# Edge walk of a graph layer with a mixture of experts: the group of padding left out, and the loop moved by five groups

**Profile.** How to read it: one execution, slowest core, us unless ns; L and a number is a source line. 1 busy time by engine, 2 the same in 40 slices (tenths; PEclk the granted TensorE clock), 3 DMA queues, 4 the chain that set the end, 5 groups by cost and what they waited for, 6 DMA issues and landing times.

```text
span 2096.8 us, 54613 instructions
## 1 busy us (share of the span) xinstructions
PE 1847.6 (88%) x13356; PEld 1564.7 (75%) x13357; DVE 1571.8 (75%) x4260; ACT 766.6 (37%) x1600; POOL 1505.7 (72%) x1577
## 2 busy tenths in 40 slices
PE   0036999999999999999999999999989999899899
PEld 0004788888888888878878878778778788778778
DVE  8787787878778777777777777777667767667666
ACT  6754333333333333333333333333323333333334
POOL 7367777777777777777777777777777777777750
PEclk9987999999999999999999999999999999999999
DMA  8865555544445445444444444444444444444430
GB/s 307 298 168 151 146 146 147 144 141 147 140 140 145 141 138 149 140 143 138 138 140 138 138 140 135 135 140 138 137 134 137 138 130 135 136 132 131 133 108 16
DMA packets 211691, 302.81 MB, mean 144 GB/s; under 512 B 90040, under 2 KB 157648, under 8 KB 211664
## 3 DMA queue, kind: packets, MB, share of 16 engines
q0 software_dynamic: 75264, 205.62, 33.7%
q1 hardware_dynamic: 116288, 66.48, 11.1%
q10 hardware_dynamic: 20112, 30.41, 4.2%
HBM read 263.31 MB, written 39.06 MB: 144 GB/s over the span
## 4 chain that ended last, share of the span: by engine, by line
POOL 51%; PE 23%; issue 18%; DVE 3%; DMA 3%; POOLq 1%; ACT 1%; DVEq 0%; SPq 0%; ACTq 0%
POOL arena L405 46%; PE sums L868 6%; POOL raw L405 5%; PE ps_h_even L900 4%; PE ps_h_odd L900 4%; PE ps_y_odd L916 4%; PE ps_y_even L916 4%; DMA arena<-in_x 2%; PE ps_t L942 1%; DVE stats L478 1%; DMA feature_table<-arena 1%; POOLq L390 1%; PE ps_t L952 1%; DVE arena L529 0%; DVE stats L510 0%
## 5 line engine op out<-in xcount | busy, mean ns | idle before, releaser
L405 POOL DMA_INDIRECT arena<-feature_table,idx x1372 | 1311.7, 956 | 459.9 <-issue 415.2
L868 PE MATMUL sums<-arena,onehot 128*128 128x512 f16 x1708 | 441.3, 388 | 110.9 <-DMA arena<-feature_table,idx 52.4
L598 DVE SCALAR_TENSOR_TENSOR onehot<-node_wide,tile_base,dst_f 128x512 f32 x491 | 359.0, 748 | 106.9 <-issue 60.4
L1114 ACT ACTIVATE ps_h_even<-ps_h_even,b_sb 128x256 f32<-128x256 f32 x400 | 162.5, 444 | 534.3 <-PE ps_h_even L900 534.3
L868 PEld LDWEIGHTS sums<-arena,onehot 128*128 x1708 | 157.5, 98 | 267.0 <-issue 153.3
L1114 ACT ACTIVATE ps_h_odd<-ps_h_odd,b_sb 128x256 f32<-128x256 f32 x400 | 162.3, 445 | 519.4 <-PE ps_h_odd L900 516.9
L707 DVE TENSOR_TENSOR hid_lo<-ps_h_odd,hid_hi 128x512 fp32r<-128x512 f32 x200 | 138.1, 690 | 119.0 <-ACT hid_hi L1119 117.3
L707 DVE TENSOR_TENSOR hid_lo<-ps_h_even,hid_hi 128x512 fp32r<-128x512 f32 x200 | 137.5, 688 | 102.0 <-ACT hid_hi L1119 99.9
L900 PE MATMUL ps_h_even<-tok_hi,w_hi 128*128 128x256 f32 x800 | 193.2, 323 | 7.6 <-issue 5.9
L900 PE MATMUL ps_h_odd<-tok_hi,w_hi 128*128 128x256 f32 x800 | 190.3, 319 | 1.0 <-issue 1.0
L723 DVE SCALAR_TENSOR_TENSOR base_acc<-ps_y_even,comb,base_acc 128x256 f32<-128x256 f32 x402 | 174.7, 476 | 11.0 <-DVE comb_parts L701 10.8
(11 more groups left out here) (145 smaller groups left out, 3589.5 us busy)
## 6 DMA issues: line engine op xcount, KB each, us to landing
arena<-feature_table,idx POOLq DMA_INDIRECT x1372
out<-acc_out ACTq DMA_DIRECT2D x51, 256.0 KB
arena<-in_x SPq DMA_DIRECT2D x14, 896.0 KB, 7.9
feature_table<-arena ACTq DMA_DIRECT2D x14, 896.0 KB, 7.6
edge_sums<-staged SPq DMA_DIRECT2D x98, 128.0 KB
self_rows<-feature_table SPq DMA_DIRECT2D x49, 256.0 KB
agg<-edge_sums SPq DMA_DIRECT2D x49, 256.0 KB
x<-in_x SPq DMA_DIRECT2D x49, 256.0 KB
```

The costliest lines, as they stand in the source:

```text
L405: pool.indirect_dma_start(into, None, table, bass.IndirectOffsetOnAxis(ap=idx[:, c:c + 1], axis=0)).then_inc(row_in[u], 16)
L598: v.scalar_tensor_tensor(onehot[:, bass.ds(at, CHUNKS * P)].rearrange("p (c n) -> p c n", n=P), node_wide[:, 0:P].unsqueeze(1).to_broadcas ...
L868: mm = pe.matmul(sums[:, bass.ds(b, 2 * D)], onehot[:, bass.ds(a + j * P, P)], row, start=(first and j == 0), stop=False, skip_group_check ...
L1114: g = act.activation(ps_h[e & 1][:, f * P2:(f + 1) * P2], ps_h[e & 1][:, f * P2:(f + 1) * P2], ACT.Gelu, bias=b1_sb[:, e * HALVES + f:e * ...
```

**Old kernel.**

| | before |
|---|---|
| time, median of 3 (us) | 2096.19 (2094.48 to 2096.41) |
| the profiled execution's own time (us) | 2098.65 |
| its span (us) | 2096.8 |
| PE busy | 1847.6 (88%) |
| DVE busy | 1571.8 (75%) |
| POOL busy | 1505.7 (72%) |
| chain that ended last, by engine | POOL 51%; PE 23%; issue 18% |
| gathers from the table, into arena and into raw | 1372 + 148 |

**Reference program.**

```python
# x: 12500 x 256, src and dst: 200000 edges sorted by dst (dst = 12500 * uniform ** 2)
feat = layernorm(x)
agg = segment_sum(feat[src], dst, 12500)
x = x + relu((agg + feat) @ weight1)
tokens = layernorm(x)
probs = softmax(tokens @ router_w.T)         # 8 experts, the best 2, weights made to sum to 1
out = tokens
for e in range(8):
    out = out + combine[:, e:e + 1] * (gelu(tokens @ w1[e] + b1[e]) @ w2[e] + b2[e])
x = x + out
```

**Patch.** Group 0 is neither gathered nor walked. Groups 1 to 4 are walked ahead of the loop, and 48 passes of the loop go from a round's slot 5 to the next round's slot 4, each with a unit beside it if its pair is summed. The walks of groups 389, 390 and 391 stand within parts 0 and 1 of the 49th unit: TensorE walks the last one behind the output product of part 1 and ahead of that unit's transposes of the sums. The waits for the rows held in SBUF and for the split weights now stand ahead of the walk of group 5; they stood ahead of group 7 and of group 8.

```diff
@@ -56,6 +56,8 @@
 RAW_BATCHES = RAW_GROUPS * CHUNKS // RAW_TILES
 assert RAW_BATCHES * RAW_TILES == RAW_GROUPS * CHUNKS and RAW_BATCHES == SLOTS
 ROW_SLOTS = SLOTS - 1
+PAD_GROUPS, FIRST_SLOT = (GROUPS * GROUP - EDGES) // GROUP, 5
+assert 0 < PAD_GROUPS < FIRST_SLOT < SLOTS
 assert ITERS == RAW_GROUPS * RAW_EVERY + 1 and RAW_EVERY == 4
 PREFETCH = 5
 MAXES = 2 * D
@@ -239,6 +241,14 @@
             engine.reg_mov(into, ((it * (RAW_EVERY - 1) + (RAW_EVERY - 1)) >> 2) + RAW_GROUPS)
             engine.reg_alu(into, into, it + 1, ALU.max)
 
+        def round_order(it):
+
+            return [(it + (FIRST_SLOT + k) // SLOTS, (FIRST_SLOT + k) % SLOTS) for k in range(SLOTS)]
+
+        def fills(it, u):
+
+            return it + 1 if u >= PAD_GROUPS else it
+
         def wait_table(engine):
 
             for k in range(T_BUFFERS):
@@ -281,7 +291,8 @@
                          ).then_inc(raw_idx_in, 16)
             over_batches(sp, load_x)
             for u in range(SLOTS):
-                sp.dma_start(idx[:, u * CHUNKS:(u + 1) * CHUNKS], src[u]).then_inc(idx_in[u], 16)
+                sp.dma_start(idx[:, u * CHUNKS:(u + 1) * CHUNKS],
+                             src[u if u >= PAD_GROUPS else SLOTS + u]).then_inc(idx_in[u], 16)
             for buf, ap in ((group_max_i, group_max), (dst_i, dst),
                             (router_raw[:, :].rearrange("p (k e) -> p k e", k=HALVES),
                              router_t.rearrange("(k p) e -> p k e", p=P)),
@@ -345,29 +356,42 @@
             sp.reg_mov(tile, 0)
             sp.reg_mov(unit, 0)
             sp.reg_mov(summed, 0)
-            with sp.Fori(0, ITERS) as it:
-                load_ends(it)
+            def serve(it, u, landed):
+
+                if u == SLOTS - 1:
+                    lone_wait(idx_in[u], (it + 1) * 16)
+                sp.wait_ge(row_in[u], landed * (16 * CHUNKS))
+                sp.dma_start(idx[:, u * CHUNKS:(u + 1) * CHUNKS],
+                             src[(it + 1) * SLOTS + u]).then_inc(idx_in[u], 16)
+                store_sums(u)
+
+            load_ends(0)
+            for u in range(PAD_GROUPS, FIRST_SLOT):
+                serve(0, u, fills(0, u))
+            with sp.Fori(0, ITERS - 1) as it:
                 last_slot_rows(sp, last_rows, it)
                 sp.reg_mov(limit, pairs_ready())
                 with sp.If(sp.snap(unit) < sp.snap(limit)):
                     next_unit()
-                for u in range(SLOTS):
-
-                    if u == SLOTS - 1:
-                        lone_wait(idx_in[u], (it + 1) * 16)
-                    landed = it + 1 if u < SLOTS - 1 else sp.snap(last_rows, min_val=RAW_GROUPS, max_val=ITERS)
-                    sp.wait_ge(row_in[u], landed * (16 * CHUNKS))
-                    sp.dma_start(idx[:, u * CHUNKS:(u + 1) * CHUNKS],
-                                 src[(it + 1) * SLOTS + u]).then_inc(idx_in[u], 16)
-                    store_sums(u)
-                    if u == PREFETCH:
+                for k, (r, u) in enumerate(round_order(it)):
+                    if u == 0:
+                        load_ends(r)
+                    serve(r, u, fills(r, u) if u < SLOTS - 1 else sp.snap(
+                        last_rows, min_val=RAW_GROUPS, max_val=ITERS))
+                    if k == PREFETCH:
                         sp.reg_mov(limit, pairs_ready())
                         with sp.If(sp.snap(unit) < sp.snap(limit)):
                             sums_ahead()
+            m = sp.snap(unit, min_val=0, max_val=PAIRS - 1)
+            load_x1(m, PAIRS - 1 - m)
+            for u in range(FIRST_SLOT, SLOTS):
+                serve(ITERS - 1, u, ITERS)
+            sums_ahead()
+            sp.reg_add(unit, unit, 1)
             with sp.While(lambda: sp.snap(unit) < PAIRS):
                 next_unit()
             for u in range(SLOTS):
-                sp.wait_ge(idx_in[u], (ITERS + 1) * 16)
+                sp.wait_ge(idx_in[u], fills(ITERS, u) * 16)
 
 
         @block.gpsimd
@@ -397,7 +421,7 @@
             wait_table(pool)
 
             def gather(it, u):
-                lone_wait(idx_in[u], (it + 1) * 16)
+                lone_wait(idx_in[u], fills(it, u) * 16)
                 for j in range(CHUNKS):
                     c = u * CHUNKS + j
                     at = RAW_GROUPS * raw_cols + j * 2 * D
@@ -411,7 +435,7 @@
                     pool.wait_ge(slot_free[u], it)
                     gather(it, u)
 
-            for u in range(ROW_SLOTS):
+            for u in range(PAD_GROUPS, ROW_SLOTS):
                 gather(0, u)
             with pool.Fori(0, RAW_GROUPS) as q:
                 for r in range(1, RAW_EVERY):
@@ -796,7 +820,7 @@
             v.reg_mov(unit, 0)
             v.reg_mov(used, 0)
             load_ends(0)
-            prepare(0, 0)
+            prepare(PAD_GROUPS, PAD_GROUPS)
             for u in range(SLOTS):
                 if u + 1 < RAW_BATCHES:
                     raw_moments(u + 1)
@@ -805,22 +829,31 @@
                 if u > 0:
                     raw_low(u - 1)
                     low_weights(u - 1)
-                walk(0, u)
+                if PAD_GROUPS <= u < FIRST_SLOT:
+                    walk(0, u)
             raw_low(RAW_BATCHES - 1)
             low_weights(SLOTS - 1)
-            with nc.Fori(1, ITERS, engines=[v.engine], head_slot={v.engine: 0}) as it:
+            v.wait_ge(w_lo, SLOTS)
+            with nc.Fori(0, ITERS - 1, engines=[v.engine], head_slot={v.engine: 0}) as it:
                 v.reg_mov(limit, tile_value() >> 1)
                 with v.If(v.snap(unit) < v.snap(limit)):
                     m = unit_value()
-                    for u in range(SLOTS):
-                        walk(it, u)
-                        part(m, u)
+                    for k, (r, u) in enumerate(round_order(it)):
+                        walk(r, u)
+                        part(m, k)
                     v.reg_add(unit, unit, 1)
                 with v.Else():
-                    v.reg_mov(here, count[0])
-                    with v.Fori(0, SLOTS) as u:
-                        walk_alone(it * SLOTS + u)
+                    v.reg_mov(here, count[FIRST_SLOT])
+                    with v.Fori(0, SLOTS) as k:
+                        walk_alone(it * SLOTS + FIRST_SLOT + k)
                     load_ends(it + 1)
+            for u in range(EXPERTS):
+                if u < 2:
+                    walk(ITERS - 1, FIRST_SLOT + u)
+                part(unit_value(), u)
+                if u == 1:
+                    walk(ITERS - 1, FIRST_SLOT + 2)
+            v.reg_add(unit, unit, 1)
             with v.While(lambda: v.snap(unit) < PAIRS):
                 for u in range(EXPERTS):
                     part(unit_value(), u)
@@ -875,12 +908,12 @@
                 pe.reg_add(at, at, CHUNKS * P)
                 pe.reg_alu(at, at, AT - 1, ALU.bitwise_and)
 
-            def walk(it, u, first_round=False):
+            def walk(it, u):
                 if u < SLOTS - 1:
-                    pe.wait_ge(row_in[u], (it + 1) * (16 * CHUNKS))
-                elif not first_round:
+                    pe.wait_ge(row_in[u], fills(it, u) * (16 * CHUNKS))
+                else:
                     pe.wait_ge(row_in[u], pe.snap(last_rows, min_val=RAW_GROUPS, max_val=ITERS) * (16 * CHUNKS))
-                sum_group(u, False, None if first_round and u == 0 else (u - 1) % SLOTS)
+                sum_group(u, False, (u - 1) % SLOTS)
                 with pe.While(lambda: ends_left(u) > 0):
                     pe.reg_alu(bank, bank, 512, ALU.bitwise_xor)
 
@@ -955,7 +988,7 @@
                                            skip_group_check=True)
                 mm.then_inc(logits_done, 1)
 
-            def part(m, u, has_front=True):
+            def part(m, u, has_front=True, last_walk=None):
 
                 if u == EXPERTS - 1 and has_front:
                     pe.wait_ge(normed_ready, m + 1)
@@ -970,6 +1003,8 @@
                 if u == 0:
                     logits(m)
                 if u == 1 and has_front:
+                    if last_walk is not None:
+                        walk(ITERS - 1, last_walk)
                     transpose_agg(m)
                 if u == 2 and has_front:
                     graph_product(m)
@@ -994,14 +1029,11 @@
             for register, value in ((step1, 1), (tile1, 1), (at, 0), (bank, 0), (unit, 0), (raw_at, 0)):
                 pe.reg_mov(register, value)
             load_ends(0)
-            for u in range(SLOTS):
-                if u == SLOTS - 1:
-                    pe.wait_ge(lo_ready, LN_BATCHES + 1)
-                walk(0, u, first_round=True)
-            load_ends(1)
+            for u in range(PAD_GROUPS, FIRST_SLOT):
+                walk(0, u)
             pe.wait_ge(lo_ready, LN_BATCHES + RAW_BATCHES)
             pe.wait_ge(w_lo, 8)
-            with pe.Fori(1, ITERS) as it:
+            with pe.Fori(0, ITERS - 1) as it:
 
```

(22 more changed lines are left out.)

**Estimate beforehand.** The prediction took GpSimd's gathers, one every 1.25 us, as the pace from the end of the table to the last group. Its terms, -5.0 + 6 - 4.8, gave about -4 us: 2092.3 us, range 2086 to 2099.

**Outcome.** The kernel needs nearly the same time, 0.33% more.

| | before | after |
|---|---|---|
| time, median of 6 (us) | 2096.3 (2094.48 to 2097.28) | 2103.53 (2101.18 to 2106.07) |
| span of the profiled execution | 2096.8 | 2100.1 |
| PE, POOL busy | 1847.6, 1505.7 | 1849.9, 1505.8 |
| gathers from the table | 1520 | 1516 |
| start of the first, of the last gather | 115.65, 2029.18 | 112.81, 2033.49 |

The change makes the kernel slower: 1.0033 times the time before, 95% interval 1.0023 to 1.0043, 7.2 us between the medians. The loss beyond its pace is the last start less the first start less 1.25 us for each gather between them. It holds waits and also gathers that take longer themselves: of the 14.8 us before, 10.0 lie ahead of 185 us, where eight gathers took 1.9 to 2.5 us each in place of 0.95 beside VectorE's preparation, and none is a wait for a slot. Of the 12.1 us that came with the change, 11.4 are idle time between gathers.

What follows compares the result with a forecast made beforehand.

Steps and rivals of the forecast that it cites:

- four gathers less: From the table's end to the last group: skipping group 0 removes four gathers at 1.25 us each, -5.0 us.
- GpSimd's lost lead: From the loop's start: GpSimd, without its three to four groups in hand, goes only as fast as TensorE frees slots, +6 us.
- an earlier transpose of the last pair's sums: At the end: part 1 is done before the last walk, so transposes follow it by 8.3 instead of 13.1 us, -4.8 us.
- The barrier costs 1 to 2 us at the loop's start: The 41st gather waits for group 5's walk behind the last weight split and slips from 174.67 by 1 to 2 us.
- The lag of TensorE behind the barrier: Behind the barrier: TensorE's largest lag against GpSimd's pace, 3 us at first, about 5 behind the first round whose slot 7 needs no gathers.
- What follows them is unchanged: At the kernel's end: the stretch behind the transposes of the last pair's sums keeps its length.
- The strongest way to a slower time: TensorE holds GpSimd in every round with many tile ends: start loss 14 us or more, about 2101 us; slower given 0.11.

**Why the prediction was wrong.**

The prediction was 2092.3 us, 4 us faster, in a range up to 2099; the kernel took 2103.5 us, 7.2 slower. Its sum was three terms: four gathers less (-5.0), GpSimd's lost lead (+6), and an earlier transpose of the last pair's sums (-4.8), with what follows unchanged.

The main cause of the outcome is the second term. The moved loop lets GpSimd come to its first freed slot with no lead over TensorE: the slot of group 16 had been free for 1.4 us when its gather began, and for 13.6 us before. Beyond its pace of 1.25 us a gather GpSimd lost 26.9 us where it had lost 14.8. With the padding skipped and the loop unmoved, it lost 14.5 us and the kernel took 2091.6 us; with only the lead taken from that same loop, by letting GpSimd run five groups ahead and not eight, it lost 23.7 us and the kernel took 2101.0 us.

- **Four gathers less save 5.0 us: right, but only for a kernel whose GpSimd is the pace from the start.** Skipped alone, they gave 0.9967 times the time, with the last gather 7.5 us earlier, 2.2 of them from an earlier start. In the moved loop they give next to nothing: with the padding gathered and walked again it took 2105.5 us against 2103.5, and its last gather started 1.9 us earlier.
- **The barrier costs 1 to 2 us at the loop's start: near.** The walk of group 5 came at 173.40 (forecast 175.5) and the 41st gather at 174.84, after a wait 1.9 us longer than the ordinary gap. But GpSimd had started 2.8 us earlier than in the trace before, which was lost again by this point. Why it started earlier is open: with the padding skipped alone the first gather came at 113.42 us, with the moved loop alone at 113.22, and of the kernel before there is one trace only.
- **The lag of TensorE behind the barrier: the mechanism was right, its size was not.** The prediction took TensorE's rhythm from the kernel before, 3 us of lag at first and about 5 in all. Against the kernel before, the gathers of the changed one lost 4.4 us up to 215 us (1.9 by the wait at the barrier, 2.4 by waits behind it), 3.8 at the loop's first jump back, 2.8 behind the first round without gathers for slot 7, and 1.2 later. So 9.0 us came behind the barrier's own wait by 330 us, where about 5 were forecast. The piece at the jump back was not foreseen: the rhythm taken over had a gap of 0.91 us there. TensorE stood still for 3.45 us and came back at half clock, and the next walk came 8.6 us behind the one before, the one after it 7.2. The Trainium skill, page "Runtime: NRT & Kernel Launch", section "Instruction fetch mechanics", says that a taken branch whose target lies outside the blocks already held has to fetch it before execution goes on. A block of code did come in within that gap, but only 2.5 us after its start, and one also came in where the unmoved loop's gap was 1.57 us; no run here moved the code at this place alone, so what makes the gap long stays open. What the gap costs the gathers is better known. With the same 4.2 to 4.3 us of lead just ahead of it, they lost 3.8 us at a mean clock of 0.83 of full speed over 205 to 225 us, 2.5 at 0.91 (in a kernel that differs only at its end), and 1.2 at 1.00 (with the padding gathered and walked again). With 8.2 us of lead, in the kernel whose loop began at slot 7, they lost 0.4 at 0.91.
- **The transposes come 4.8 us earlier after the last walk: right.** 8.5 us against 13.1, -4.6. The load, put down at 2.5 us with no row behind it, took 2.8 from its issue to the transposes.
- **"What follows them is unchanged": wrong, by +3.5 us** (55.0 against 51.5). TensorE waited 6.09 us for the sums and came back at the lower of its two clocks, 1.2 GHz, a mean of 0.66 of full speed over 2040 to 2050 us. With that wait filled by 22 products that nobody reads, the clock stayed at 1.00, and the stretch fell by 1.8 us. The Trainium skill, page "TensorE: Matmul & The Clock Gate", section "What's actually happening", says that the throttled state is the default and activity releases it; the two runs agree. The other part is a jump over a loop that no longer turns: 1.91 us of standing still, which went away when that loop was taken out (53.4 us). So the end's gain was 1.1 us and not 4.8.

The strongest way to a slower time that the prediction named (GpSimd held by TensorE in every round with many ends of tiles, about 2101 us) came near in its time and was right in part: GpSimd was held, but at three places within the first five rounds, up to 330 us. Then the lead came back; the slot of group 64 had been free for 9.0 us when its gather began, that of group 144 for 21, as in the kernel before. The prediction gave that way too small a chance, as it took a rhythm of equal length on two engines for a loss that stays small. With no lead, a hitch of TensorE goes straight on to the gathers and from them to the end.

One thing stays open. The two traces differ by 3.3 us and the medians by 7.2: the kernel before was traced in a long execution (2.4 us above its median), the changed one in a short one (1.6 below). The changed kernel's executions spread over 2101.2 to 2106.1 us and those of the moved loop with the padding kept over 2100.8 to 2109.0; both of these traces are of executions near the lower end, so what the longest ones lose is in no trace here. A part of it may be gathers that take longer late in the kernel: behind 345 us, 13 gathers of the changed kernel took 1.05 to 1.46 us in place of 0.95, 4.3 us in all; the same kernel without its empty loop, traced in an execution of 2103.46 us, had 22 with 6.4 us, and the one with its loop from slot 7 had 17 with 6.4 us. Most of these ran beside one operation of VectorE, beside which more gathers kept their usual length, so their cause stays open too.

**What to carry to other kernels.**

Where a ring of buffers joins two engines of nearly the same rhythm, find out from the timeline how many places the leading engine has in hand when the following one starts, and treat that lead as part of what a moved barrier costs: here, cutting GpSimd's lead by three groups (15 us) cost 9.4 us of time, and a gap of over 3 us on TensorE cost the gathers 0.4 us with 8.2 us of lead and 2.5 with 4.2. An idle wait on TensorE is to be priced with the clock it comes back with, and a peeled or emptied loop with the jump it leaves behind. Of two changes made together, try the smaller alone: the padding skipped alone was the faster kernel.

**What the runs showed of the hardware that was not expected.**

- Jumping past the code of a loop with no turns cost TensorE 1.9 us where a block of code came in (1.91, 1.89 and 1.56 us in three kernels); with the loop taken out on all three engines, the gap was gone.
- The same gap of 3.2 to 3.8 us on TensorE left the clock at 0.83, 0.83, 0.91 and 1.00 of full speed over 205 to 225 us in four executions, and the gathers behind it lost 3.8, 4.1, 2.5 and 1.2 us, all four with 4.2 to 4.3 us of lead ahead of it. One trace doesn't tell what such a gap costs.
- Eight gathers took 1.9 to 2.5 us each in place of 0.95 while VectorE subtracted 128x1536 and 128x1024 elements for the preparation, in the kernel before: most of what GpSimd lost there beyond its pace.
- A wait of about 6 us on TensorE cost another 1.7 us behind it in lower clock: the eight small matmuls behind it took 0.42 to 0.48 us in place of 0.28.
- The profile named a one-hot of VectorE as the releaser of the 3.45 us gap, although the one-hot that this walk needs had been built 5 us before: a releaser inferred from the last event is to be checked against the order of the work.
